# Cross attention on one core: ScalarE's exponentials moved around three emptyings of a shared PSUM bank

**Profile.** The page is one execution under the profiler, slowest core; times in us unless marked ns, Lnnn a source line. Parts: engine busy times, 40 slices in busy tenths (PEclk is TensorE's granted clock), DMA queues, the critical chain, the costliest instruction groups (busy, mean ns, idle before and its releaser), DMA issues.

```text
span 903.4 us, 24664 instructions
## 1 busy us (share of the span) xinstructions
PE 867.0 (96%) x6634; PEld 835.9 (93%) x6634; DVE 744.9 (82%) x3878; ACT 714.5 (79%) x2637; POOL 532.2 (59%) x646
## 2 busy tenths in 40 slices
PE   5689999999999999999999999999999999999995
PEld 4588999999999999999999999999999999999984
DVE  4378788888888888888888888888888888889883
ACT  4578788888888888888888888888888888888851
POOL 7846557765555776555577655557765555775210
PEclk9999999999999999999999999999999999999995
DMA  7544454545445454544455444444545445544310
GB/s 275 143 134 132 104 136 127 140 133 138 125 121 140 128 143 134 133 129 123 130 143 136 135 130 132 123 132 139 139 134 132 129 125 132 138 110 107 95 51 29
DMA packets 71258, 116.50 MB, mean 129 GB/s; under 512 B 15360, under 2 KB 45520, under 8 KB 71120
## 3 DMA queue, kind: packets, MB, share of 16 engines
q1 hardware_dynamic: 70592, 114.75, 46.8%
q10 hardware_dynamic: 528, 0.17, 0.1%
HBM read 41.79 MB, written 10.81 MB: 58 GB/s over the span
## 4 chain that ended last, share of the span: by engine, by line
PE 92%; ACT 3%; DVE 2%; POOL 1%; issue 1%; DMA 1%; SPq 0%; POOLq 0%; ACTq 0%; DVEq 0%
PE yP L531 32%; PE sharedP L400 18%; PE stP L515 9%; PE scoresP L490 8%; PE sharedP L426 4%; PE sharedP L461 4%; PE sharedP L444 4%; PE sharedP L446 3%; PE sharedP L467 2%; PE sharedP L448 2%; PE sharedP L430 2%; PE stP L502 2%; PE sharedP L436 1%; ACT prob L673 1%; PE sharedP L453 1%
## 5 line engine op out<-in xcount | busy, mean ns | idle before, releaser
L673 ACT ACTIVATE prob<-scoresP,nm 128x116 f32<-128x116 f32 x1280 | 353.8, 370 | 0.0
L531 PE MATMUL yP<-rhs,probT 116*128 116x138 f32 x2560 | 353.7, 280 | 0.0
L531 PEld LDWEIGHTS yP<-rhs,probT 116*128 116x128 f32 x2560 | 323.8, 189 | 1.7 <-issue 0.3
L859 DVE SCALAR_TENSOR_TENSOR yp<-yP,prob 128x116 f32<-128x116 f32 x1280 | 277.0, 271 | 28.2 <-PE yP L531 27.8
L826 DVE TENSOR_REDUCE nm<-scoresP 128x4 f32<-128x464 f32 x320 | 202.6, 634 | 51.0 <-PE scoresP L490 50.9
L689 ACT ACTIVATE probT<-stP 116x512 f32<-116x512 f32 x320 | 193.4, 604 | 16.0 <-PE stP L515 16.0
L490 PE MATMUL scoresP<-ks,qs 96*128 96x240 f32 x640 | 135.4, 293 | 7.2 <-ACT prob L673 7.2
L515 PE MATMUL stP<-qs,ks 100*116 100x256 f32 x640 | 138.3, 297 | 0.8 <-ACT probT L689 0.7
L1100 POOL TENSOR_TENSOR clo<-cT,cvhi 128x464 fp32r<-128x464 f32 x32 | 37.8, 1181 | 133.2 <-DVE fsh L941 133.0
L490 PEld LDWEIGHTS scoresP<-ks,qs 96*128 96x128 f32 x640 | 101.3, 191 | 9.6 <-ACT prob L673 5.6
L859 DVE DVE_READ_ACCUMULATOR yp<-yP,prob 128x1 f32 x1280 | 103.8, 81 | 0.0
(11 more groups left out here) (141 smaller groups left out, 1817.6 us busy)
## 6 DMA issues: line engine op xcount, KB each, us to landing
xT<-in_xt SPq DMA_DIRECT2D x32, 384.0 KB, 3.3
qs<-qhi SPq DMA_DIRECT2D x128, 96.0 KB, 2.1
ks<-kdhi SPq DMA_DIRECT2D x128, 90.0 KB, 2.1
xn_both<-in_x SPq DMA_DIRECT2D x32, 320.0 KB, 3.2
out_y<-y_both SPq DMA_DIRECT2D x32, 320.0 KB, 2.6
qs<-qhi SPq DMA_DIRECT2D x128, 64.0 KB, 2.0
cT<-in_ctxt SPq DMA_DIRECT2D x32, 240.0 KB, 3.8
ks<-kdhi SPq DMA_DIRECT2D x128, 60.0 KB, 2.0
```

Source lines behind the costliest of these rows:

```text
L531: last = mm(yP[u % 2][:, q, h * YW:(h + 1) * YW], probT[:, u % 2, h, q * P:(q + 1) * P], rhs[b % 2][:, PAIR_AT[u], h * ZW:h * ZW + YW], st ...
L673: last = nc.scalar.activation(prob[:, u, k, :], sc[:, k, 0:T], ACT.Exp, bias=nm[:, u // HALF, k // 2, k % 2, u % HALF:u % HALF + 1])
L859: last = v.scalar_tensor_tensor(yp[:, 2 * q + h, :], yP[u % 2][:, q, at:at + T], 1.0, prob[:, u, 2 * q + h, :], ALU.mult, ALU.mult, accum_ ...
```

**Starting point.**

| what | value |
|---|---|
| median of 3 runs (lowest, highest) | 905.73 us (903.38, 906.81) |
| the profiled execution's own time, its span | 905.13 us, 903.4 us |
| busy: TensorE, VectorE, ScalarE, GpSimd | 867.0, 744.9, 714.5, 532.2 us |
| TensorE busy in the 300 us from 400 to 700 us, and in the 300 us from 100 to 400 us | 300.00 us, 300.00 us |
| share of the chain that ended last: TensorE, ScalarE, VectorE | 92%, 3%, 2% |
| one exponential of a unit (L673), one copy of its image scores (L670), mean | 370 ns, 179 ns |
| copy and four exponentials of the unit at 452.49 us, from start to end | 1.12 us |

**Computes.**

```
q = heads(x @ W_q); k_t, v_t = heads(text @ W_k), heads(text @ W_v)
probs_t = softmax(q k_t^T * scale)
text_out = probs_t v_t
fused = q k_ip^T * scale + 0.5 * l2norm(probs_t text) l2norm(ip)^T
ip_out = softmax(fused) * spatial_mask @ v_ip
out = (text_out + ip_out) @ W_out + b_out + x
```

**Change tried.** Only ScalarE's list changes. In the step of the third Q tile (`Q2`, step 9) the unit's exponentials stand ahead of the emptying, and the copy of the row maxima comes last; before, the order was emptying, row maxima, exponentials. In the steps of the transposed K (step 1) and of the first two output tiles (step 6) a pair of exponentials stands ahead of the emptying and a pair behind it; before, all four stood behind.

```diff
+            def exp_half(b, u, q):
+                if not is_unit(b, u):
+                    return
+                sc = ...
+                if q == 0:
+                    act.wait_ge(max_done, UNITS * b + u + 1)
+                    wait(act, yp_done, UNITS * (b - 1) + u + 1)
+                    ...
+                    copy(heads_of(sip[b % 3], u), ...)
+                for h in range(2):
+                    last = nc.scalar.activation(prob[:, u, 2 * q + h, :], sc[:, 2 * q + h, 0:T], ACT.Exp, ...)
+                if q == QB - 1:
+                    last.then_inc(exp_done, 1)
+
             def exp_unit(b, u):
-                ...
+                for q in range(QB):
+                    exp_half(b, u, q)
...
-            BEFORE_EXP = (K_TRANSPOSED, PIP, TILE2, TILES01, Q2)
+            BEFORE_EXP, AMID_EXP = (PIP, TILE2), (K_TRANSPOSED, TILES01)
...
-                    if piece in BEFORE_EXP:
+                    if piece in AMID_EXP:
+                        exp_half(*unit(b, s + 1), 0)
                         bank_piece(piece, b + off)
-                    if s % HALF == HALF - 1:
-                        max_rows(b, s // HALF)
-                    exp_unit(*unit(b, s + 1))
-                    if s == 8:
-                        roots(b - 1)
-                    if piece not in BEFORE_EXP:
+                        exp_half(*unit(b, s + 1), 1)
+                    elif piece == Q2:
+                        exp_unit(*unit(b, s + 1))
                         bank_piece(piece, b + off)
+                        max_rows(b, 1)
+                    else:
+                        if piece in BEFORE_EXP:
+                            bank_piece(piece, b + off)
+                        if piece == PIP:
+                            max_rows(b, 0)
+                        exp_unit(*unit(b, s + 1))
+                        if s == 8:
+                            roots(b - 1)
+                        if piece not in BEFORE_EXP:
+                            bank_piece(piece, b + off)
```

More of the change, by code:

```diff
@@ L659, in split_first_x, with exp_unit @@
                 copy(xhi[:], xT[0][:]).then_inc(x_high, 1)
-            def exp_unit(b, u):
+            def exp_half(b, u, q):
                 if not is_unit(b, u):
                     return
[L665 to L668, removed]
                 sc = scoresP[u % 2][:, 0:2 * QB * T_ALL].rearrange("p (k t) -> p k t", t=T_ALL)
[L670 to L675, removed]
+                if q == 0:
+                    act.wait_ge(max_done, UNITS * b + u + 1)
+                    wait(act, yp_done, UNITS * (b - 1) + u + 1)
+                    if u == 0:
+                        wait(act, fused_done, b - 2)
+                    copy(heads_of(sip[b % 3], u),
+                         sc[:, :, T:T_ALL].rearrange("p (q h) n -> p q h n", q=QB))
+                for h in range(2):
+                    last = nc.scalar.activation(prob[:, u, 2 * q + h, :], sc[:, 2 * q + h, 0:T], ACT.Exp,
+                                                bias=nm[:, u // HALF, q, h, u % HALF:u % HALF + 1])
+                if q == QB - 1:
+                    last.then_inc(exp_done, 1)
+            def exp_unit(b, u):
+                for q in range(QB):
+                    exp_half(b, u, q)
             def max_rows(b, g):
```

**Outcome.** Slower: a run takes 2.3% more time than it did.

The changed kernel takes 925.63 us (median of 6 runs, 922.96 to 926.35), against 904.66 us for the kernel before (6 runs): ratio 1.0228, 95% interval 1.0205 to 1.0251. It is 21.0 us slower. The profiled execution has a span of 923.8 us, 20.4 us more than before.

The account below looks back on a forecast made before the run. The prediction took TensorE to bound the kernel, never idle from 100 to 700 us. Its terms summed to 1.2 us a pass, in some 29 full passes 35 us: 941 us, shaded to 938 us, range 916 to 952 us.

Parts of the forecast that it names:

- step 9: Third Q tile's step: nmT at 453.3 instead of 452.58, so TensorE would stand for about 0.7 us.
- step 1: Transposed K's step: pair waits for row maxima, emptying ends near 458.5; TensorE stands 0.75 us, taken as 0.5 us net.
- step 6: First two output tiles' step: the pair should about fit ScalarE's idle time; nothing counted.
- shading: Sum of 941 us lowered to 938 us, since VectorE may reach the maxima earlier once TensorE stands.
- the filled idle times of ScalarE: 1.05 us before the third Q tile and 0.48 us before the transposed K; both off the path, can gain nothing.
- VectorE held back: In step 1's net term: step 9's later image exponential holds VectorE back by half a microsecond.

**Why the prediction was right, and where it was not.**

**What was forecast:** 938 us, 916 to 952, slower; measured 925.63 us, against 904.66 before. The direction and its cause held: TensorE's busy time had no gap between 100 and 700 us before, so the filled idle times of ScalarE could bring next to nothing, and what was put ahead of two emptyings made TensorE wait. (Start times show that TensorE was held a little in two places of a pass even before: the transposed scores behind `nmT`, ScalarE's copy of the row maxima, took 0.34 us of the chain and in other steps 0.24, and the next Q, behind GpSimd's split of its input x into a high and a low part, took 1.97 us and 1.88 after the change. The change makes `nmT` later and not earlier.) The size was too large: 35 us before shading, 21 us measured.

**Main cause.** (A pass has ten steps, 0 to 9. Step 9 is that of the third Q tile, step 1 that of the transposed K; TensorE's next transposed scores wait for `nmT`. Times are counted from a common event of each pass, the end of the first output product in step 8.) The moved exponentials need row maxima that VectorE finishes late, and in ScalarE's fixed order everything behind them waits too. In step 9 ScalarE, which had idled 1.05 us there, idled 0.63 us for the maxima and then did 1.05 us of exponentials, so `nmT` came 0.62 us later than before (3.90 us after the event, 3.28 before). In step 1 the emptying of the transposed K came 0.92 us later (9.16 us after the first output product, 8.24 before), and TensorE finished the second output product 0.75 us later. That is the loss of a pass, less some 0.05 us that comes back in step 3; a pass went from 26.36 to 27.07 us. When VectorE took the maxima of step 9 by 0.47 us earlier in a kernel with that step changed alone, its time fell from 920.34 to 908.57 us, though ScalarE's order stayed as it was. With ScalarE's old order and the same early maxima it was 907.55 us, so the order itself then cost next to nothing. For step 1 the wait for maxima (0.86 us with that step changed alone) is read from the trace; no run moved those maxima.

**Step 9, forecast 0.7 us a pass:** 0.60 us measured. The chain was read rightly: `nmT` was to end 0.72 us later and ended 0.62 us later. The copy and four exponentials that now stand ahead took 1.05 us to the start of Q2's emptying, not the 1.14 I had put in.

**Step 1, forecast 0.5 us a pass net: this is the term that failed.** Its own delay was sized well (0.75 us forecast, 0.74 us a pass measured with this step changed alone, a kernel of 923.51 us, 20.5 us slower than before). What was wrong is how much of it is left behind the stand in step 9. I let the 0.7 us of that stand hide a part, and took VectorE to be held back by half a microsecond through the late image exponential; 0.75 - 0.7 + 0.5 is about the 0.5 us that I took. But VectorE's maxima of step 1 came 7.67 us after the first output product, 7.69 before: that half microsecond was not there. So step 9's whole stand was hidden, and 0.75 - 0.60 leaves about the 0.14 us that the trace shows. Changed alone, step 9 cost 17.3 us and step 1 cost 20.5 us, together 21.0 us: about the larger, not the sum. Both waits are for maxima that a chain of VectorE and GpSimd times, and this chain does not wait for the standing TensorE; so only the larger of the two delays sets the pass.

**VectorE held back:** the image exponential did end later, by 0.27 us (5.30 us after the first output product, 5.03 before), and VectorE waited 0.25 us for it. Yet the two instructions on the image probabilities (`pip`) behind it took 0.99 us in place of 1.28, and the delay was gone; the last section shows why that may be.

**Step 6 (the first two output tiles), forecast nothing:** it was not changed by itself, but nothing is lost in the trace. From the end of Q's product in step 3 to the end of the first output product in step 8 it takes 13.12 us before and 13.11 after.

**Shading:** I took 3 us off because VectorE might gain on a standing TensorE. It does come earlier relative to TensorE, by the 0.60 us, and that belongs in step 1, where it hides step 9's stand in full, rather than in a shading at the end.

**What to carry to other kernels.**

Before moving work ahead of an emptying, look at what the moved work itself waits for: idle time of an engine is filled for nothing if the filler's input comes late, and in a fixed order everything behind it is late too. When a change delays two points of one loop, measure both from a common event on the chain that feeds them: if that chain does not wait for the engine that stands, the larger delay counts, and the sum is too much. An engine that is never idle can still stand close to several waits. Here TensorE's first load comes 0.05 us after what releases it wherever it waits for `nmT` or for K's emptying. Before the change it already came 0.05 us after `nmT`, and 0.20 us after K's emptying: the one had no time to spare, the other 0.15 us.

**What was not expected of the hardware.**

Two instructions of VectorE (`pip`, the image probabilities of a batch, just ahead of step 1's row maxima) end with GpSimd's instructions, not after a time of their own. Timeline of VectorE and GpSimd, kernel before:

```profile
481.02 0.98 POOL L1112 TENSOR_TENSOR cvlo<-clo 128x464 fp32r<-128x464 f32 x1
...
481.50 1.28 DVE L956 SCALAR_TENSOR_TENSOR pip<-fexp,smask,frec 128x80 f32<-128x80 f32 x2
...
481.94 0.74 POOL L1142 TENSOR_TENSOR q_high_w<-q_high_w,q_low_w 64x256 f32<-64x256 f32 x1
```

The same, kernel after, with the start of the sum that waits for the image exponential:

```profile
491.62 0.32 DVE L963 TENSOR_REDUCE fsum<-fexp 128x40 f32<-128x160 f32 x1 [0.25 <-ACT fexp L712]
...
491.65 0.95 POOL L1127 TENSOR_TENSOR cvlo<-clo 128x464 fp32r<-128x464 f32 x1
...
492.42 0.99 DVE L971 SCALAR_TENSOR_TENSOR pip<-fexp,smask,frec 128x80 f32<-128x80 f32 x2
...
492.57 0.74 POOL L1157 TENSOR_TENSOR q_high_w<-q_high_w,q_low_w 64x256 f32<-64x256 f32 x1
```

The pair ends 0.10 us after GpSimd's sum `q_high_w` (482.78 and 482.68; 493.41 and 493.31), wherever it began; with the transposed K's step changed alone it is the same (491.22 and 491.12). A late start of VectorE is made up by shorter instructions, which would explain why its maxima keep their place. With VectorE's maxima of step 9 taken earlier and ScalarE's old order, `fsh` (VectorE's image scores less their maxima), from which GpSimd's list starts, ended 0.12 us later; GpSimd's sum, the end of the pair and the maxima of step 1 then all came 0.12 us later too (7.15, 7.25 and 7.81 us after the first output product, against 7.03, 7.13 and 7.68 before; medians of the passes), though the image exponential ended at 5.03 us as before.

The Trainium skill (SBUF — State Buffer, SBUF: two separate sides) says that VectorE and GpSimd share a pair of ports, which the first to start holds for its whole instruction while the other is blocked, among others when VectorE's instruction has two SBUF inputs and GpSimd's reads SBUF. The three ends above, each 0.10 us behind GpSimd's, agree with that. No run here took GpSimd's sum away, so the lock is not shown to be the cause.
